# Two mixture-of-experts passes on one core: VectorE's tile loop as one line of steps, with a table for each step

## The chip, the core and the metric

The kernel runs on one NeuronCore of a Trainium2 chip: one TensorE (PE), one VectorE (DVE), one ScalarE (ACT), one GpSimd (POOL), one SyncE (SP) that only issues transfers, and the core's 16 DMA engines. The metric is the device time of one execution, in microseconds (us), as the median of several runs; lower is better.

## The reference, cut to what matters

A block of a network: half a mixture of experts, attention over the 16 heads of each token, and the same half mixture of experts again. 4096 tokens of 1024 floats, 32 experts, four of them per token. In all of it the numbers are 32-bit floats.

```python
x = x + 0.5 * ffn(layernorm(x), gate_w, up_w, down_w, topk_idx, topk_weight)
x = x + attention(layernorm(x), wq, wk, wv, wo, inv_freq)
x = x + 0.5 * ffn(layernorm(x), gate_w, up_w, down_w, topk_idx, topk_weight)

def ffn(x, ...):                       # x: 4096 x 1024
    xs = x[tok_sorted]                 # a row for every pair of token and expert, sorted by expert
    g = ragged_dot(xs, gate_w)         # per expert 1024 -> 512
    u = ragged_dot(xs, up_w)           # per expert 1024 -> 512
    o = ragged_dot(silu(g) * u, down_w)   # per expert 512 -> 1024
    y = zeros.at[tok_sorted].add(o * weight)
```

## The kernel before, in words

**Stages.** `routing` sorts the pairs of token and expert into tiles of 128 rows, so that a tile has one expert, and leaves small tables (the expert of each tile, the tokens of its rows, their weights). `moe("m1", ...)` is the first mixture, `scores_pass` and `values_pass` are the attention, `moe("m2", ...)` is the second mixture. Only the two calls of `moe` and the end of `routing` are touched. Of 160 possible tiles a run of these inputs uses 132 in either mixture: each expert has four of them, some have five. Loops run over all 160, and `when(used > ...)` skips the rest.

**What a tile does.** Every matmul is made of three of a shorter type (`three_pass`): an operand is split into a high part, which ACT rounds (`hi`), and a rest, which DVE subtracts (`lo`); PE multiplies high by high, high by rest and rest by high. For tile n, PE runs `up(n)`, then `down(n-1)`, then turns the product `mid` of tile n on its side (L809, four small matmuls into `m_ps_m`), then `gate(n+1)`. ACT applies silu to the gate's result (L866), rounds the turned `mid` to `m_hi` (L858) and the next rows to `m_x_hi` (L847). DVE multiplies silu by up (L951, `m_mid`), makes the rests `m_m_lo` (L955) and `m_x_lo` (L935), turns the gathered rows (L930, `m_xt`), and adds the weighted result to the rows of sums (L941, `accumulate`). POOL gathers the next rows (L718), and moves the sums: after `accumulate` it scatters them (L731), waits for that, and loads the next tile's (L726).

**What an expert needs.** Its gate, up and down weights (2 MB each) come in as they lie in memory, into `nat_gate_down` (gate and down share it) and `nat_up`. DVE turns them in 32 by 32 blocks into `turned_gate_down` and `turned_up` (`turn`, L916, four instructions each), ACT makes the high parts (`hi`, L842), DVE the rests (`lo`, L922). There is one set of finished weights, so an expert's are made while the one before is finishing. In m1 the turned down weights are also stored to memory (`turned_down_weights`), and the next turn of gate waits for that store (`down_moved`); m2 loads them instead of turning them again. SP issues these transfers on one queue, each after a wait for the turn that frees its buffer.

**What sets DVE's order.** Every engine runs its program in order. In each tile DVE and ACT read one table twice (`by_switch`, L642: does the next tile begin an expert, does this one) and branch to one of four bodies. In the last tile of an expert DVE makes the rests of the next gate and up, and in m1 turns the next down. In the first tile of an expert it does the tile's own steps, then the rests of down, the turn of the next gate and the turn of the next up, one after the other. The loop body holds two tiles, since the row buffers (`xg`, `x_hi`, `x_lo`) are two separate tensors each and their number is fixed in the code.

## Time and profile before

| | |
|---|---|
| median of 3 runs | 7495.26 us (7482.37 to 7495.97) |
| the profiled execution, its own time | 7489.16 us |
| its span in the trace | 7487.5 us |
| PE busy | 6864.5 us (92%) |
| DVE busy | 4244.2 us (57%) |
| ACT busy | 2323.5 us (31%) |
| POOL busy | 1897.6 us (25%) |
| m1, by the first and last m_hi of ACT | 224.2 to 2778.9 us |
| m2, by the same | 5034.5 to 7458.1 us |

A busy time is the union of an engine's instructions. PE's matmuls overlap one another, so that 92% says that something is nearly always in it, not that it is at its peak. What PE waits for, and in which stage, is in the view of waits; an idle engine that nobody waits for costs nothing. PE's clock has two levels, 1.2 and 2.4 GHz; the granted clock of a stretch is told as a share of the higher one.

### The profile page before, as it was taken

What the parts mean: (1) busy time and instruction counts of PE and PEld (TensorE: products, weight loads), DVE (VectorE), ACT (ScalarE), POOL (GpSimd) and SP (SyncE); (2) the same over time, 40 slices, a digit from 0 to 9 for tenths busy, and PEclk for the clock granted to TensorE, in tenths of its full rate; (3) what the DMA queues carried; (4) which work ended last, traced back from release to release, by engine and by line L of the source; (5) the groups of instructions that cost most, each with busy time, mean ns of one, the idle gap of its engine ahead of it and who ended that gap; (6) DMA issues with size and microseconds to landing.
All of it is one profiled execution on the core that took longest, in us unless ns stands there. A gap on an engine that the chain in (4) does not pass through costs nothing. (4 is left out here: it accounts for less than half of the span.)

```text
span 7487.5 us, 109772 instructions
## 1 busy us (share of the span) xinstructions
PE 6864.5 (92%) x32880; PEld 5469.7 (73%) x32881; DVE 4244.2 (57%) x5782; ACT 2323.5 (31%) x3591; POOL 1897.6 (25%) x2164
## 2 busy tenths in 40 slices
PE   4799999999999978999997999969999999999997
PEld 2577777777777766888876777757777777777776
DVE  8565565556566646666664433435555555555554
ACT  5222222222222214555553222222223222232221
POOL 0333333333333330000000000013434334333333
PEclk9899999999999988999998999989999999999999
DMA  8777777767878752111102232256566665656663
GB/s 293 177 191 177 183 191 178 181 170 191 190 179 195 183 139 81 46 48 45 50 35 109 106 112 101 104 135 167 164 166 168 161 163 165 168 165 172 166 179 114
DMA packets 608797, 1105.34 MB, mean 148 GB/s; under 512 B 45538, under 2 KB 447458, under 8 KB 596192
## 3 DMA queue, kind: packets, MB, share of 16 engines
q1 hardware_dynamic: 462432, 663.04, 36.6%
q0 software_dynamic: 127872, 408.00, 17.6%
q10 hardware_dynamic: 18432, 33.56, 1.2%
q8 instruction: 29, 0.48, 0.0%
q14 instruction: 32, 0.26, 0.0%
HBM read 825.51 MB, written 306.18 MB: 151 GB/s over the span
## 5 line engine op out<-in xcount | busy, mean ns | idle before, releaser
L718 POOL DMA_INDIRECT m_xg<-normalized_rows,m_x_at x1080 | 1137.9, 1054 | 474.5 <-issue 256.4
L77 PE MATMUL m_ps_g<-m_w_hi,m_x_hi 128*128 128x512 f32 x2112 | 899.7, 426 | 94.8 <-DVE m_x_lo L935 77.3
L858 ACT CAST m_m_hi<-m_ps_m 128x512 fp32r<-128x512 f32 x266 | 155.9, 586 | 2641.5 <-PE m_ps_m L809 2641.5
L78 PE MATMUL m_ps_g<-m_w_lo,m_x_hi 128*128 128x512 f32 x2112 | 871.8, 413 | 0.0
L79 PE MATMUL m_ps_g<-m_w_hi,m_x_lo 128*128 128x512 f32 x2112 | 868.6, 411 | 0.0
L77 PE MATMUL m_ps_o<-m_w_hi,m_m_hi 128*128 128x512 f32 x2112 | 841.4, 398 | 15.7 <-DVE m_w_lo L922 7.9
L79 PE MATMUL m_ps_o<-m_w_hi,m_m_lo 128*128 128x512 f32 x2112 | 840.3, 398 | 0.0
L78 PE MATMUL m_ps_o<-m_w_lo,m_m_hi 128*128 128x512 f32 x2112 | 840.0, 398 | 0.0
L79 PE MATMUL m_ps_u<-m_w_hi,m_x_lo 128*128 128x512 f32 x2112 | 838.5, 397 | 0.0
L77 PE MATMUL m_ps_u<-m_w_hi,m_x_hi 128*128 128x512 f32 x2112 | 838.1, 397 | 0.0
L78 PE MATMUL m_ps_u<-m_w_lo,m_x_hi 128*128 128x512 f32 x2112 | 837.8, 397 | 0.0
L955 DVE TENSOR_TENSOR m_m_lo<-m_ps_m,m_m_hi 128x512 fp32r<-128x512 f32 x266 | 184.0, 692 | 974.0 <-ACT m_m_hi L858 973.8
L714 POOL COPY m_x_at<-x_rows_at 128x4 int32 (+1 forms) x270 | 61.7, 229 | 2399.0 <-POOLq L161 2369.8
L951 DVE TENSOR_TENSOR m_mid<-m_mid,m_ps_u 128x512 f32<-128x512 f32 x266 | 181.8, 684 | 836.6 <-PE m_ps_u L79 835.9
L922 DVE TENSOR_TENSOR m_w_lo<-m_turned_gate_down,m_w_hi 128x1024 fp32r<-128x1024 f32 x512 | 592.0, 1219 | 80.9 <-ACT m_w_hi L842 80.7
L77 PEld LDWEIGHTS m_ps_g<-m_w_hi,m_x_hi 128*128 128x128 f32 x2112 | 422.0, 200 | 207.5 <-DVE m_x_lo L935 78.3
L842 ACT CAST m_w_hi<-m_turned_gate_down 128x1024 fp32r<-128x1024 f32 x512 | 498.9, 1049 | 72.1 <-DVE m_turned_gate_down L916 55.9
L916 DVE STREAM_TRANSPOSE m_turned_gate_down<-m_nat_gate_down 128x1024 f32<-128x1024 f32 x392 | 452.7, 1212 | 95.8 <-DMA turned_down_weights<-m_turned_gate_down 73.9
L79 PEld LDWEIGHTS m_ps_g<-m_w_hi,m_x_lo 128*128 128x128 f32 x2112 | 419.9, 199 | 103.6
L78 PEld LDWEIGHTS m_ps_g<-m_w_lo,m_x_hi 128*128 128x128 f32 x2112 | 421.6, 200 | 90.2
L77 PEld LDWEIGHTS m_ps_o<-m_w_hi,m_m_hi 128*128 128x128 f32 x2112 | 399.7, 189 | 112.7 <-DVE m_w_lo L922 8.4
L79 PEld LDWEIGHTS m_ps_o<-m_w_hi,m_m_lo 128*128 128x128 f32 x2112 | 399.7, 189 | 97.3
(258 smaller groups left out, 12438.0 us busy)
## 6 DMA issues: line engine op xcount, KB each, us to landing
m_nat_gate_down<-n_L_ffn_gate_weight_dram SPq DMA_DIRECT2D x264, 512.0 KB
m_nat_up<-in_L_ffn_up_weight_dram SPq DMA_DIRECT2D x264, 512.0 KB, 14.2
m_nat_gate_down<-n_L_ffn_down_weight_dram SPq DMA_DIRECT2D x128, 512.0 KB, 10.6
turned_down_weights<-m_turned_gate_down SPq DMA_DIRECT2D x32, 2048.0 KB, 18.3
m_turned_gate_down<-turned_down_weights SPq DMA_DIRECT2D x32, 2048.0 KB, 8.8
attention_weights<-s_prob_t ACTq DMA_DIRECT2D x128, 256.0 KB, 2.4
v_prob_t<-attention_weights SPq DMA_DIRECT2D x32, 1024.0 KB, 5.7
m_xg<-normalized_rows,m_x_at POOLq DMA_INDIRECT x1080, 4.0
```

Of the source, the lines that this page charges most:

```text
L77: nc.tensor.matmul(out, x_hi, w_hi, start=start, stop=False)
L78: nc.tensor.matmul(out, x_hi, w_lo, start=False, stop=False)
L79: return nc.tensor.matmul(out, x_lo, w_hi, start=False, stop=stop)
L714: nc.gpsimd.tensor_copy(x_at[t.par][:], self.x_rows_at[:, :, bass.ds(t.n, 1)].rearrange("p b o -> p (b o)")).then_inc(x_at_set, 1)
L718: nc.gpsimd.indirect_dma_start(xg[t.par][:, b * 256:(b + 1) * 256], None, self.xn.rearrange("n (a h) -> (n a) h", a=4), bass.IndirectOffse ...
L842: nc.scalar.copy(w_hi[:, block_of(kind, i), :].rearrange("p k w -> p (k w)"), turned_pair(kind, i)).then_inc(hi_done[kind], 1)
L858: nc.scalar.copy(m_hi[:].rearrange("p k t -> p (k t)"), ps_m[:]).then_inc(mhi_done, 1)
L916: nc.vector.transpose(dst, src).then_inc(turned_done[kind], 1)
L922: nc.vector.tensor_tensor(w_lo[:, block_of(kind, i), :].rearrange("p k w -> p (k w)"), turned_pair(kind, i), hi.bitcast(F32), ALU.subtract ...
L951: nc.vector.tensor_tensor(by_block(mid), by_block(mid), by_column(ps_u), ALU.mult).then_inc(mid_done, 1)
L955: nc.vector.tensor_tensor(m_lo[:].rearrange("p k t -> p (k t)"), ps_m[:], m_hi[:].rearrange("p k t -> p (k t)").bitcast(F32), ALU.subtract ...
```

## The change

- `routing` makes four tables in place of one, each with an entry for every tile: the expert to work on, or 99 for nothing. `HERE`: this tile is the first of an expert. `LATE`: the next tile is the first of an expert, and this one is not. `ALONE`: the next is first, and this one too (a one-tile expert). `AFTER`: the tile before was the first of an expert, and this one is not.
- DVE's tile is written once, as a line of steps. Each step that belongs to weights reads its own table (`found`) and is skipped where the entry is 99. The loop takes one tile per turn; the row buffers are one tensor each, and the half is picked by a register.
- The turns of the next expert's weights lie in three tiles: up in the first tile of an expert, between `mid` and `accumulate`; gate in the second, between `m_x_lo` and `mid`; down (m1) in the last, as before. `accumulate` and the rests of down stand ahead of `m_m_lo`, where they stood behind it.
- ACT is written as a line too: the high parts of down come before `m_hi`, where they came behind it, and it waits for `down(n-1)` in every tile.
- SP's loop begins at another point, so that its waits come in the new order of the turns. In m1 it issued the loads of down and of up together, and later gate's with the store; now gate's load and the store are followed by up's load, and then by down's.

What DVE does in the first tile of an expert in m1, before: the end of the row that the branch for a first tile runs after `accumulate`. `m_nat_...` are the weights as loaded, `m_turned_...` the turned ones.

```order
L922 TENSOR_TENSOR m_w_lo<-m_turned_gate_down,m_w_hi 128x1024
L899 ISA
L904 REGISTER_ALU
L906 REGISTER_ALU
L916 STREAM_TRANSPOSE m_turned_gate_down<-m_nat_gate_down 128x16x2x32 x4
L916 STREAM_TRANSPOSE m_turned_up<-m_nat_up 128x16x2x32 x4
```

The same engine and tile now, behind `mid` and up to `accumulate`:

```order
L655 ISA
L655 TENSOR_LOAD tile_tables
L655 ISA x2
L662 COMPARE_AND_BRANCH
L911 ISA
L920 REGISTER_ALU
L928 STREAM_TRANSPOSE m_turned_up<-m_nat_up 128x16x2x32 x4
L662 UNCONDITIONAL_BRANCH
L665 UNCONDITIONAL_BRANCH
L961 ISA
L963 ISA
L963 SCALAR_TENSOR_TENSOR m_sums<-m_ps_o,slot_weight,m_sums 128x1024
```

The turn of up moved from the end of the tile to a place ahead of `accumulate`, behind a read of its table and a branch.

The second place is the second tile of an expert, on the same engine. Before, it is a tile without weights:

```order
L935 TENSOR_TENSOR m_x_lo<-m_xt,m_x_hi 128x1024
L949 REGISTER_ALU
L951 TENSOR_TENSOR m_mid<-m_mid,m_ps_u 128x512
L955 TENSOR_TENSOR m_m_lo<-m_ps_m,m_m_hi 128x512
L927 ISA
L930 STREAM_TRANSPOSE m_xt<-m_xg 128x4x8x32
```

Now, between `m_x_lo` and what leads to `mid`:

```order
L957 TENSOR_TENSOR m_x_lo<-m_xt,m_x_hi 128x1024
L655 ISA
L655 TENSOR_LOAD tile_tables
L655 ISA x2
L662 COMPARE_AND_BRANCH
L911 ISA
L916 REGISTER_ALU
L918 REGISTER_ALU
L928 STREAM_TRANSPOSE m_turned_gate_down<-m_nat_gate_down 128x16x2x32 x4
L662 UNCONDITIONAL_BRANCH
L665 UNCONDITIONAL_BRANCH
```

The turn of gate moved one tile on, to a place ahead of that tile's `mid`.

The diff, cut to its core:

```diff
+                here, late, alone, after = (same[:, k, :] for k in range(4))
+                link(nc.vector.tensor_tensor(here[:, 1:TILES], te[:, 1:TILES], te[:, 0:TILES - 1], ALU.is_equal))
+                link(nc.vector.scalar_tensor_tensor(here[:, 1:TILES], here[:, 1:TILES], float(OLD), te[:, 1:TILES],
                                                     ALU.mult, ALU.max))
-                link(nc.vector.tensor_copy(self.switch, same[SWITCH_AT:W, :]))
+                link(nc.vector.memset(here[:, 0:1], 0.0))
+                link(nc.vector.tensor_scalar(opens[:], here, float(E), float(OLD), ALU.is_lt, ALU.mult))
+                nc.vector.tensor_tensor(late[:, 0:TILES], here[:, 1:TILES + 1], opens[:, 0:TILES], ALU.max)
+                link(nc.vector.tensor_tensor(after[:, 1:TILES], here[:, 0:TILES - 1], opens[:, 1:TILES], ALU.max))
+                link(nc.vector.tensor_scalar(opens[:], opens[:], -1.0, float(OLD), ALU.mult, ALU.add))
+                link(nc.vector.tensor_tensor(alone[:, 0:TILES], here[:, 1:TILES + 1], opens[:, 0:TILES], ALU.max))
+                for k in range(2):
+                    at = slice((k + 1) * SWITCH_AT, (k + 1) * SWITCH_AT + 1)
+                    link(nc.vector.tensor_copy(self.tables[k], same[at, 2 * k:2 * k + 2, :].rearrange("p k t -> p (k t)")))
...
-            xg = [sb(f"xg{b}", [P, D]) for b in range(2)]
+            xg = sb("xg", [P, 2, D])
             xt = sb("xt", [P, DB, P])
-            x_hi = [sb(f"x_hi{b}", [P, DB, P], F32R) for b in range(2)]
-            x_lo = [sb(f"x_lo{b}", [P, DB, P], F32R) for b in range(2)]
+            x_hi = sb("x_hi", [P, 2 * DB, P], F32R)
+            x_lo = sb("x_lo", [P, 2 * DB, P], F32R)
...
+            HERE, LATE, ALONE, AFTER = range(4)
+            def entry(eng, table, n):
+                return eng.value_load(self.tables[table // 2][0:1, bass.ds(table % 2 * (TILES + 1) + n, 1)], min_val=0,
+                                      max_val=OLD)
...
+            def found(eng, table, n, body):
+                e = entry(eng, table, n)
+                when(eng, e < E, lambda: body(e))
...
-                def expert(e, e_next):
+                def expert(e, e_next, e_after):
                     if keeps:
-                        load_after(GATE, e, DOWN, e)
-                        load_after(UP, e, UP, e_next)
                         load_after(DOWN, e, GATE, e_next)
                         sp.dma_start(kept_rows(e), turned_gd[:]).then_inc(down_moved, 16)
+                        load_after(UP, e_next, UP, e_after)
+                        load_after(GATE, e_next, DOWN, e_next)
                     else:
-                        load_after(GATE, e, GATE, e_next)
-                        load_after(UP, e, UP, e_next)
                         sp.wait_ge(lo_done[GATE], e * PAIRS + PAIRS)
                         sp.dma_start(turned_gd[:], kept_rows(e)).then_inc(down_moved, 16)
-                with sp.Fori(0, E - 1) as j:
-                    expert(j, j + 1)
-                expert(E - 1, E - 1)
+                        load_after(UP, e_next, UP, e_after)
+                        load_after(GATE, e_next, GATE, e_after)
...
+                    def next_parts(e):
+                        hi(GATE, e)
+                        act.wait_ge(gu_done, t.n + 1)
+                        hi(UP, e)
+                    if not last:
+                        x_parts(At(t.n + 1, None, 1 - t.par))
+                    act.wait_ge(gate_done, t.n + 1)
+                    if not first:
+                        act.wait_ge(mt_done, t.n)
+                    nc.scalar.activation(by_block(mid), by_column(ps_g), ACT.Silu).then_inc(silu_done, 1)
+                    if first:
+                        hi(DOWN, 0)
+                    else:
+                        found(act, LATE, t.n, next_parts)
+                        act.wait_ge(down_done, t.n)
+                        found(act, HERE, t.n, lambda e: hi(DOWN, e))
+                    act.wait_ge(mt_done, t.n + 1)
+                    nc.scalar.copy(m_hi[:].rearrange("p k t -> p (k t)"), ps_m[:]).then_inc(mhi_done, 1)
+                    found(act, ALONE, t.n, next_parts)
...
+                def turn_x(n, first=False):
+                    dve.wait_ge(xg_in[0], (n >> 1) * 64 + 64)
+                    if not first:
+                        dve.wait_ge(xg_in[1], ((n + 1) >> 1) * 64)
+                        dve.wait_ge(xlo_done, n)
+                    def turn_half(par):
+                        nc.vector.transpose(xt[:].rearrange("p k (b s) -> p b k s", s=Q),
+                                            xg[:, par, :].rearrange("p (b k r) -> p b k r", b=4, r=Q)).then_inc(xt_done, 1)
+                    if isinstance(n, int):
+                        turn_half(n % 2)
+                    else:
+                        when(dve, (n & 1) < 1, lambda: turn_half(0), lambda: turn_half(1))
+                def x_parts(n):
+                    at = bass.ds((n & 1) * DB, DB)
...
-                def tile(t, last=False):
-                    first = isinstance(t.n, int) and t.n == 0
-                    def middle():
-                        dve.wait_ge(silu_done, t.n + 1)
-                        dve.wait_ge(gu_done, t.n + 1)
-                        nc.vector.tensor_tensor(by_block(mid), by_block(mid), by_column(ps_u), ALU.mult).then_inc(mid_done, 1)
-                    def middle_lo():
-                        dve.wait_ge(mhi_done, t.n + 1)
-                        nc.vector.tensor_tensor(m_lo[:].rearrange("p k t -> p (k t)"), ps_m[:],
-                                                m_hi[:].rearrange("p k t -> p (k t)").bitcast(F32),
-                                                ALU.subtract).then_inc(mlo_done, 1)
-                        if not last:
-                            turn_x(At(t.n + 2, t.half + 1, t.par))
-                        if not first:
-                            accumulate(t.n - 1)
-                    def body(e_next, e_down):
-                        if not last:
-                            x_parts(At(t.n + 1, None, 1 - t.par))
-                        if e_down is None:
-                            if e_next is not None:
-                                lo(GATE, e_next)
-                            middle()
-                            if e_next is not None:
-                                lo(UP, e_next)
-                            middle_lo()
-                            if e_next is not None:
-                                turn(DOWN, e_next)
-                        else:
-                            middle()
-                            middle_lo()
-                            if first:
-                                turn(DOWN, 0)
-                            lo(DOWN, e_down)
-                            turn(GATE, e_down + 1)
-                            turn(UP, e_down + 1)
-                            if e_next is not None:
-                                lo(GATE, e_next)
-                                lo(UP, e_next)
-                                turn(DOWN, e_next)
-                    by_switch(dve, t, body)
+                def tile(n, last=False):
+                    first = isinstance(n, int) and n == 0
+                    if not last:
+                        x_parts(n + 1)
+                    if not first:
+                        found(dve, AFTER, n, lambda e: turn(GATE, e + 1))
+                        found(dve, LATE, n, lambda e: lo(GATE, e))
+                    dve.wait_ge(silu_done, n + 1)
+                    dve.wait_ge(gu_done, n + 1)
+                    nc.vector.tensor_tensor(by_block(mid), by_block(mid), by_column(ps_u), ALU.mult).then_inc(mid_done, 1)
+                    if first:
+                        turn(DOWN, 0)
+                        turn(UP, 1)
+                        lo(DOWN, 0)
+                    else:
+                        found(dve, LATE, n, lambda e: lo(UP, e))
+                        found(dve, HERE, n, lambda e: turn(UP, e + 1))
+                        accumulate(n - 1)
+                        found(dve, HERE, n, lambda e: lo(DOWN, e))
+                    dve.wait_ge(mhi_done, n + 1)
+                    nc.vector.tensor_tensor(m_lo[:].rearrange("p k t -> p (k t)"), ps_m[:],
+                                            m_hi[:].rearrange("p k t -> p (k t)").bitcast(F32),
+                                            ALU.subtract).then_inc(mlo_done, 1)
+                    if not last:
+                        turn_x(n + 2)
+                    if not first and keeps:
+                        found(dve, LATE, n, lambda e: turn(DOWN, e))
+                    def alone(e):
+                        turn(GATE, e)
+                        lo(GATE, e)
+                        lo(UP, e)
+                        turn(DOWN, e)
+                    found(dve, ALONE, n, alone)
...
+                with dve.Fori(1, TILES - 1) as n:
+                    when(dve, used > n - 1, lambda: tile(n))
```

## Rows read from the trace of the kernel before

**Rows 1.** Waits of PE in m1, 300 to 2820 us: total, times, longest.
```profile
PE m_ps_m L809 <- DVE m_mid L951: 169.1, 31, 5.9
```
**Rows 2.** Waits of PE in m2, 5060 to 7480 us.
```profile
PE m_ps_m L809 <- DVE m_mid L951: 75.9, 32, 5.6
```
**Rows 3.** Line L858, one per tile: durations in ns, first and last start; m1.
```profile
L858 ACT CAST m_m_hi<-m_ps_m x133: 585/586/590, 224.2 to 2778.9; 128x512 fp32r<-128x512 f32 x133
```
**Rows 4.** The same line in m2.
```profile
L858 ACT CAST m_m_hi<-m_ps_m x133: 585/586/588, 5034.5 to 7458.1; 128x512 fp32r<-128x512 f32 x133
```
**Rows 5.** ACT's timeline, m1, around an expert's first tile: start, duration [idle <-releaser].
```profile
1434.70 0.59 ACT L858 CAST m_m_hi<-m_ps_m 128x512 fp32r<-128x512 f32 x1 [2.17 <-PE m_ps_m L809]
...
1452.01 0.59 ACT L858 CAST m_m_hi<-m_ps_m 128x512 fp32r<-128x512 f32 x1 [11.01 <-PE m_ps_m L809]
1452.49 3.90 ACT L842 CAST m_w_hi<-m_turned_gate_down 128x1024 fp32r<-128x1024 f32 x4
...
1475.05 0.58 ACT L858 CAST m_m_hi<-m_ps_m 128x512 fp32r<-128x512 f32 x1 [16.76 <-PE m_ps_m L809]
...
1493.69 0.59 ACT L858 CAST m_m_hi<-m_ps_m 128x512 fp32r<-128x512 f32 x1 [11.00 <-PE m_ps_m L809]
```
**Rows 6.** DVE's timeline in the same first tile and the two behind it.
```profile
1446.01 0.69 DVE L951 TENSOR_TENSOR m_mid<-m_mid,m_ps_u 128x512 f32<-128x512 f32 x1 [2.04 <-PE m_ps_u L79]
...
1455.64 1.28 DVE L941 SCALAR_TENSOR_TENSOR m_sums<-m_ps_o,slot_weight,m_sums 128x1024 f32<-128x1024 f32 x1 [1.17 <-DMA m_sums<-after_first_moe,m_sums_at]
1456.84 4.62 DVE L922 TENSOR_TENSOR m_w_lo<-m_turned_gate_down,m_w_hi 128x1024 fp32r<-128x1024 f32 x4
1463.01 4.62 DVE L916 STREAM_TRANSPOSE m_turned_gate_down<-m_nat_gate_down 128x1024 f32<-128x1024 f32 x4 [1.55 <-DMA turned_down_weights<-m_turned_gate_down]
1467.56 4.58 DVE L916 STREAM_TRANSPOSE m_turned_up<-m_nat_up 128x1024 f32<-128x1024 f32 x4
...
1473.17 0.68 DVE L951 TENSOR_TENSOR m_mid<-m_mid,m_ps_u 128x512 f32<-128x512 f32 x1
...
1477.44 1.24 DVE L941 SCALAR_TENSOR_TENSOR m_sums<-m_ps_o,slot_weight,m_sums 128x1024 f32<-128x1024 f32 x1
...
1496.07 1.24 DVE L941 SCALAR_TENSOR_TENSOR m_sums<-m_ps_o,slot_weight,m_sums 128x1024 f32<-128x1024 f32 x1
```
**Rows 7.** A short stretch behind PE's wait: busy, granted clock (PEclk), DMA share, GB/s.
```profile
1475.00:1478.00 3.00, 2.92 (x9) 2.36 (x9) 2.33 (x3) 1.04 (x2) 0.00 (x0) 0.61 1.22 203
```
**Rows 8.** Line L642, the table reads of DVE's sequencer: ns, min/median/max.
```profile
L642 DVEq TENSOR_LOAD <-tile_tables x530: 298/303/321, 214.3 to 7448.7; - x177
```
**Rows 9.** DVE's timeline across a turn of the loop, with two reads, m2.
```profile
5619.29 1.28 DVE L941 SCALAR_TENSOR_TENSOR m_sums<-m_ps_o,slot_weight,m_sums 128x1024 f32<-128x1024 f32 x1 [0.32 <-DMA m_sums<-out_dram,m_sums_at]
5621.54 1.26 DVE L935 TENSOR_TENSOR m_x_lo<-m_xt,m_x_hi 128x1024 fp32r<-128x1024 f32 x1 [0.97 <-issue]
```
**Rows 10.** Waits of DVE in m1, 300 to 2820 us.
```profile
DVE m_turned_gate_down L916 <- DMA turned_down_weights<-m_turned_gate_down: 59.7, 31, 2.4
```
**Rows 11.** POOL's timeline in the last, first and second tile of rows 5.
```profile
1444.83 1.00 POOL L726 DMA_INDIRECT m_sums<-after_first_moe,m_sums_at  x1 [0.82 <-POOL m_sums_at L723]
...
1479.60 1.43 POOL L731 DMA_INDIRECT after_first_moe<-m_sums,m_sums_at  x1 [8.35 <-DVE m_sums L941]
1490.03 0.18 POOL L723 COPY m_sums_at<-slot_rows 128x2 int32 x1 [8.99 <-DMA after_first_moe<-m_sums,m_sums_at]
```
**Rows 12.** ACT's timeline at the start of m1.
```profile
261.95 0.58 ACT L858 CAST m_m_hi<-m_ps_m 128x512 fp32r<-128x512 f32 x1 [27.44 <-PE m_ps_m L809]
```
**Rows 13.** DVE's timeline at the start of m1.
```profile
226.63 4.58 DVE L916 STREAM_TRANSPOSE m_turned_gate_down<-m_nat_gate_down 128x1024 f32<-128x1024 f32 x4
...
249.91 4.62 DVE L916 STREAM_TRANSPOSE m_turned_gate_down<-m_nat_gate_down 128x1024 f32<-128x1024 f32 x4 [14.19 <-DMA turned_down_weights<-m_turned_gate_down]
```
**Rows 14.** ACT's timeline at the start of m2.
```profile
5050.60 3.88 ACT L842 CAST m_w_hi<-m_turned_gate_down 128x1024 fp32r<-128x1024 f32 x4 [15.50 <-DMA m_turned_gate_down<-turned_down_weights]
...
5068.45 0.58 ACT L858 CAST m_m_hi<-m_ps_m 128x512 fp32r<-128x512 f32 x1 [12.53 <-PE m_ps_m L809]
```

94 lines of the change are left out of this document (32 added, 62 removed).

## The prediction

> **What bounds the kernel now.** The first view to read is the busy shares: PE is busy for 92% of the span, so a gain can only come from time in which PE waits or runs at its lower clock. The second is the period of a tile, which line L858 gives, since ACT rounds one `m_hi` per tile right behind PE's turn of `mid`. In the middle of m1 a tile without a switch takes 1452.01 - 1434.70 = 17.31 us [rows 5], and there PE waits for nothing: this is its matmul time. The tile in which an expert begins takes 1475.05 - 1452.01 = 23.04 us, and the one behind it 18.64 us, which is 7.06 us above two plain ones [rows 5].
>
> The third view, PE's waits by stage, names the cause: PE's turn of `mid` waits for DVE's `m_mid`, 169.1 us in 31 waits in m1 and 75.9 us in 32 in m2 [rows 1, 2]. DVE's timeline shows why. In the first tile it runs `accumulate`, the rests of down (4.62 us), then the turn of gate (4.62 us), which in m1 has waited for the store of down, then the turn of up (4.58 us), and only then the next `mid`, at 1473.17 [rows 6]. The wait alone isn't the whole loss. In the 3 us behind such a wait the granted clock is 0.61, so most of that stretch ran at the 1.2 GHz level, after PE had stood idle [rows 7]; that is the longer tile behind the switch.
>
> How much is there in all? From the first `m_hi` of m1 to the last are 2778.9 - 224.2 = 2554.7 us [rows 3]. These are 132 steps; 131 plain tiles and a shorter last step (two thirds of a tile and a little, 11.75 us) would take 2279, so 276 us are lost. In m2 it is 7458.1 - 5034.5 = 2423.6 us [rows 4], so 145 us. The first step is a case by itself. In m1 it takes 37.7 us, to 261.95 [rows 3, 12], and in m2 33.9 us, to 5068.45 [rows 4, 14]: 20.4 and 16.6 us above a plain tile. What is left over 31 switches is 255.6 us in m1 (8.2 each) and 128.3 us in m2 (4.1 each).
>
> **The change part by part.** Times in a switch are counted from T, the start of PE's turn of `mid` in an expert's first tile, 0.6 us ahead of `m_hi` (1451.4 in [rows 5]). PE wants the next `mid` at T + 17.3, and `m_m_lo` for its next `down`, two thirds of a tile on, at T + 11.6.
>
> *The first tile, m2.* `mid` starts at T - 5.4 (1446.01 [rows 6]) and lasts 0.7. Then come the two table reads, `LATE` (skipped) and `HERE` (taken). The nearest row for a read is a stretch with two reads and a turn of the loop: 5621.54 - 5619.29 = 2.25 us from one instruction to the next [rows 9]; I take 1.0 us for each read with its branch, of which the load itself is 0.303 [rows 8]. So the turn of up runs from T - 3.3 to T + 1.3. `accumulate` takes 1.25 to T + 2.5. ACT makes the high parts of down in 3.9 us [rows 5], from T + 1.1 to T + 5.0, with DVE's rests (4.62 [rows 6]) close behind, to T + 7.1. `m_m_lo` ends at T + 7.7, 3.9 us ahead of its need, and `m_xt` at T + 8.9. `m_x_hi` and `m_x_lo` follow, to T + 11.4. With `AFTER` read beneath them, the turn of gate ends at T + 16.0 and `mid` at T + 16.6. That is 0.75 us ahead of PE: the wait of m2 goes, and with it the low clock behind it. Priced at nothing: turn of up (hidden by the 5.4 us that PE still works at up and down of the tile) and the order of `m_m_lo`. If that cover went, each us would cost one per switch. **m2: -128.**
>
> *m1.* The turn of gate there also waits for the store. Before, this wait was 59.7 us in 31 [rows 10], 1.93 each; in [rows 6] it is 1.55 and the turn starts at T + 11.6, so on average it starts at T + 12.0. The turn of down that feeds the store ends about 0.4 earlier against its tile now, since `accumulate` no longer stands between. So the gate's turn starts at T + 11.6 to 12.5, and `mid` ends at T + 16.8 to 17.7: up to 0.4 us late. I take 0.2, 6 us in all. PE's idle time is then too short to be worth a low clock. **m1: -255.6 + 6 = -249.**
>
> *The start.* In m1 the first store lands 18.7 us after the first turn of down ends (226.63 + 4.58 to 249.91 [rows 13]). This turn now stands right behind `mid`, 3.2 us earlier, and after the store only gate's turn and `mid` follow, no longer up's turn: 249.9 - 3.2 + 4.6 + 0.5 = 251.8 for the second `mid` against 260.7. **-8.9.** In m2 the start waits for the load of the kept down rows (15.50 us [rows 14]), which the change hardly moves: **-1.**
>
> *Added work.* The line has six reads in m2 and seven in m1, some 6 to 7 us of DVE's sequencer in each tile. DVE's own work in a plain tile is some 5 us (five instructions of 0.7 to 1.25 [rows 6]), together 12 of 17.3, so they are hidden in plain tiles, and in switch tiles they are in the schedule above. ACT's three reads (3 us) lie in waits of 11 us [rows 5]. `routing` gains eight or nine small instructions on DVE, which ends that stage. No row shows these; the 128x512 ones of [rows 6] with 0.7 us bound them at 6 us, nothing at 0; I take **+3**, since they are smaller. At the ends `accumulate` stands a little earlier, **-1**; skipping unused tiles one at a time hides behind POOL.
>
> *Sum:* -128 - 249 - 9 - 1 + 3 - 1 = -385, against the profiled execution 7489.2 - 385 = 7104; the median stands 6.1 above this execution, so **7110 us**.
>
> A number of the skill beside a row: the load of a table entry takes 0.303 us of DVE's sequencer [rows 8]. The Trainium skill, page "DMA: Bandwidth & Descriptors", section "Latency and other measured facts", gives about 600 ns as the floor of such a load; by it the reads of the first tile would be some 0.9 us longer (an estimate for three reads), the cover in m2 would be gone, and some 5 us would stay there. The row is of this kernel and half as long, so it decides.
>
> **The rivals.**
>
> *A. The forecast:* both stalls go, 7110.
>
> *B. The store lands later.* SP now issues up's load right behind the store, and PE's faster pace packs the same bytes into less time. Each us by which gate's turn starts past T + 12.2 is paid 31 times, with the lower clock behind it. At 3 us late, some 4.4 us of the 8.2 come back in each switch of m1: 7110 + 31 x 4.2 = 7240. For it: 203 GB/s stand in [rows 7] right where these transfers run. Against it: what is behind the store on the queue was issued later, and before, the load of up stood ahead of gate's load and the store.
>
> *C. The reads don't hide.* If each read costs 1 us more than I take in the first tile, the 0.75 us of cover is gone and 2 us are late in each switch of both stages: 62 x 2 = 124, about 7235. Against it: [rows 9] already bounds a read at about 1.0 us.
>
> *D. Slower: the loop of the sums.* POOL scatters the sums, waits, and loads the next; `accumulate` now stands ahead of `m_m_lo`, so that a late load stops PE, which it couldn't before. Beside weight transfers both legs are long in places: scatter 1.43 + 8.99 = 10.4 us from 1479.60, which is 0.9 after the `accumulate` of 1477.44 to 1478.68 [rows 6, 11]; copy to load 1.0; load 1444.83 to the `accumulate` that waited for it at 1455.64, 10.8 [rows 6, 11]; `accumulate` 1.25. Together 24.4 us against a tile of 17.3, 7.1 us late for each tile. An expert's weights are 8 MB of transfers in m1 and 6 in m2, at 203 GB/s some 41 and 31 us, 2.4 and 1.8 tiles: 17 and 13 us late. The point from which it decides is 9.7 us, the distance from `accumulate` in time to `m_m_lo` too late. Past it 7 us in m1 and 3 in m2 stop PE, with the lower clock behind them some 9.5 and 4.5, against 8.2 and 4.1 that are won: about 31 x 1.7 = 53 slower, less 9 for the start, near 7535. Against it: the long scatter of 1479.60 was followed by an `accumulate` at 1496.07 that waited for nothing, so its load took under 5 us [rows 6, 11]. Both long legs don't fall in one loop there, and in the calm stretch a loop has several us to spare.
>
> *E. Nothing moves:* another wait, such as the gathered rows, stands right behind the one removed. PE waits for none of it in [rows 1, 2], so it is unlikely.
>
> **How the numbers follow.** A 0.74, B 0.13, C 0.05, D 0.05, E 0.03. Within A the ends are: all of the m1 store in time, no cost in routing and a start that gains a little more, 7110 - 6 - 3 - 5, and some tens of us for switches in which two delays meet. Low end: 7085, which also takes in a plain tile a tenth of a us shorter for up to 130 tiles. High end: 7215, which takes in half of B and C. About 0.2% (15 us) is what a measurement of this kernel can tell from no change. Faster 0.92 (A, B, C), the same 0.03 (E), slower 0.05 (D).
>
> **What the profile after would show.** Right: PE's waits for `m_mid` below 10 us in each of m1 and m2; the span between first and last `m_hi` near 2297 in m1 and 2294 in m2; the granted clock over both stages near its upper level; gate's turn in the second tile starting T + 11.4 to 12.5, and in m1 still ended by the store. B: that same wait with several us, in m1 alone. C: idle time of DVE put down to issue ahead of the gate's turn, in both stages. D: `accumulate` waiting for the load of the sums and PE waiting for `m_m_lo`. The forecast is wrong if PE waits at another place of the tile: for `m_x_lo`, for the rests of gate, or for the sums.

## The result, and the profile after

The changed kernel takes 7310.25 us (four runs, 7308.6 to 7315.91) against 7494.26 us: a ratio of 0.9759, with a 95% interval from 0.9742 to 0.9776. That is 184 us faster. The forecast was 385 us faster, 7110, and its range ended at 7215. The sign was right and the size was not.

Where the gain lies is read off PE's turn of `mid`, by its first and last start in each stage (ACT's `m_hi` won't do for the start of a stage any more, since it now stands behind the high parts of down). Before, m1 and m2:

```profile
L809 PEld LDWEIGHTS m_ps_m<-ident,m_mid x532: 137/142/232, 223.6 to 2778.4; 128*128 128x128 f32 x178
L809 PEld LDWEIGHTS m_ps_m<-ident,m_mid x532: 137/141/232, 5033.8 to 7457.7; 128*128 128x128 f32 x178
```

The same after:

```profile
L830 PEld LDWEIGHTS m_ps_m<-ident,m_mid x532: 137/141/231, 225.8 to 2735.7; 128*128 128x128 f32 x178
L830 PEld LDWEIGHTS m_ps_m<-ident,m_mid x532: 138/141/143, 4988.6 to 7278.6; 128*128 128x128 f32 x178
```

m2 went from 2424 to 2290 us, and m1 only from 2555 to 2510. PE's waits say the same. In m2 the row of [rows 2] is gone. In m1 (300 to 2760 us) the row of [rows 1] is still there, VectorE's wait for the store has grown from 59.7 [rows 10] to 157.1 us, and a wait of VectorE for the sums stands above both. That wait before:

```profile
DVE m_sums L941 <- DMA m_sums<-after_first_moe,m_sums_at: 71.0, 55, 3.0
```

And the three after (total, times, longest):

```profile
DVE m_sums L963 <- DMA m_sums<-after_first_moe,m_sums_at: 490.6, 62, 10.2
DVE m_turned_gate_down L928 <- DMA turned_down_weights<-m_turned_gate_down: 157.1, 31, 6.3
PE m_ps_m L830 <- DVE m_mid L976: 130.6, 38, 5.3
```

DVE's timeline of one switch in m1 shows how they hang together (start, duration, idle before and its releaser); it answers to [rows 6]. PE turns `mid` of the last tile at 763.12, of the first tile at T = 781.28 and of the second at 803.35:

```profile
750.83 1.28 DVE L963 SCALAR_TENSOR_TENSOR m_sums<-m_ps_o,slot_weight,m_sums 128x1024 f32<-128x1024 f32 x1 [9.60 <-DMA m_sums<-after_first_moe,m_sums_at]
...
755.54 1.23 DVE L957 TENSOR_TENSOR m_x_lo<-m_xt,m_x_hi 128x1024 f32 x1 [1.68 <-ACT m_x_hi L868]
757.83 4.63 DVE L934 TENSOR_TENSOR m_w_lo<-m_turned_gate_down,m_w_hi 128x1024 fp32r<-128x1024 f32 x4 [1.07 <-ACT m_w_hi L863]
...
762.98 4.63 DVE L934 TENSOR_TENSOR m_w_lo<-m_turned_up,m_w_hi 128x1024 fp32r<-128x1024 f32 x4
...
770.47 4.59 DVE L928 STREAM_TRANSPOSE m_turned_gate_down<-m_nat_gate_down 128x1024 f32<-128x1024 f32 x4
...
777.77 4.62 DVE L928 STREAM_TRANSPOSE m_turned_up<-m_nat_up 128x1024 f32<-128x1024 f32 x4 [1.00 <-issue]
...
798.10 4.62 DVE L928 STREAM_TRANSPOSE m_turned_gate_down<-m_nat_gate_down 128x1024 f32<-128x1024 f32 x4 [5.62 <-DMA turned_down_weights<-m_turned_gate_down]
802.65 0.65 DVE L976 TENSOR_TENSOR m_mid<-m_mid,m_ps_u 128x512 f32<-128x512 f32 x1
810.06 1.29 DVE L963 SCALAR_TENSOR_TENSOR m_sums<-m_ps_o,slot_weight,m_sums 128x1024 f32<-128x1024 f32 x1 [6.76 <-DMA m_sums<-after_first_moe,m_sums_at]
```

Read it from the top. In the tile ahead of the last one `accumulate` waits 9.6 us for its sums. So it starts 5.7 us behind PE's turn of `mid` (745.13); in the first tile, where it need not wait, it starts 1.0 us behind it. Everything behind it on VectorE is late with it: the rows, `m_x_lo`, the rests of gate (757.8), and so the rests of up and the turn of down, which ends at 775.1. From there the store takes until 798.1, and the turn of gate waits for it. The turn of up, the part of the change that this switch was built around, is in time. POOL shows what the sums wait for, in the first tile of the same switch (scatter, copy of the row numbers, load; [rows 11] before):

```profile
784.49 1.09 POOL L752 DMA_INDIRECT after_first_moe<-m_sums,m_sums_at  x1 [2.75 <-DVE m_sums L963]
798.72 0.18 POOL L744 COPY m_sums_at<-slot_rows 128x2 int32 x1 [13.14 <-DMA after_first_moe<-m_sums,m_sums_at]
799.71 1.00 POOL L747 DMA_INDIRECT m_sums<-after_first_moe,m_sums_at  x1 [0.81 <-POOL m_sums_at L744]
```

The scatter lands 14 us after its issue, and the load behind it is waited for until 810.06. Over this stretch the DMA share (the last but one column) is 1.10 without a break:

```profile
779.00:823.00 44.00, 39.26 (x168) 31.09 (x167) 22.22 (x22) 8.05 (x10) 10.04 (x14) 0.96 1.10 246
```

In the switch of [rows 5] before, there were two bursts with a pause of 5 us between, and a load of the sums (1464.51) was issued in that pause:

```profile
1446.00:1462.00 16.00, 16.00 (x72) 12.94 (x71) 8.35 (x8) 5.93 (x7) 4.94 (x6) 1.00 1.09 298
1462.00:1467.00 5.00, 5.00 (x23) 4.03 (x22) 3.99 (x4) 0.00 (x0) 1.86 (x4) 1.00 0.19 29
1468.00:1494.00 26.00, 20.84 (x87) 16.33 (x86) 10.77 (x11) 2.55 (x4) 6.41 (x8) 0.93 1.11 213
```

The 31 switches of m1 agree: before, the mean DMA share from T + 12 to T + 16 was 0.08, after, 1.04. Whether the lost pause is what makes the sums late is asked below (runs 2 and 5).

In m2 the forecast's schedule can be laid beside the rows, T = 5504.41:

```profile
5500.89 4.63 DVE L928 STREAM_TRANSPOSE m_turned_up<-m_nat_up 128x1024 f32<-128x1024 f32 x4 [1.15 <-issue]
...
5515.53 4.62 DVE L928 STREAM_TRANSPOSE m_turned_gate_down<-m_nat_gate_down 128x1024 f32<-128x1024 f32 x4
5520.07 0.65 DVE L976 TENSOR_TENSOR m_mid<-m_mid,m_ps_u 128x512 f32<-128x512 f32 x1
```

The turn of up runs from T - 3.5 to T + 1.1 (forecast T - 3.3 to T + 1.3), `mid` ends at T + 16.3 (T + 16.6), 1.0 us ahead of PE. The sums are late in m2 too: VectorE's wait for them there (5060 to 7480 us) went from 10.5 to 320.9 us. PE lost nothing by it: m2 has no turn of down and no store behind that wait (run 4 below puts the turn there, and m2 loses 59 us). The forecast did not see this wait in m2 either; that it did no harm there was luck.

Means over the 31 switches of m1, from the same timelines (the row of the store holds VectorE's whole time from one turn to the other); "end of the turn of down" is counted from PE's turn of `mid` in the last tile:

| | before | after |
|---|---|---|
| end of the turn of down | 8.8 | 11.0 |
| from there to the turn of gate (the store) | 20.5 | 23.0 |
| the turn of gate starts | T + 12.0 | T + 16.3 |
| PE waits for `mid` | 5.5 | 4.1 |
| the switch tile, the tile behind it | 22.9, 19.9 | 21.5, 19.5 |

### The profile page after: what moved, and what is told of

It reads as the page before. It is cut to its first block and busy times, and to the rows that moved or that the text cites. A ratio compares the mean times of both kernels' runs of the same rounds, so it can differ in the third digit from the quotient of the medians.

```text
span 7307.9 us, 118786 instructions
## 1 busy us (share of the span) xinstructions
PE 6804.5 (93%) x32880; PEld 5419.1 (74%) x32881; DVE 4245.4 (58%) x5789; ACT 2310.5 (32%) x3591; POOL 1856.2 (25%) x2164
## 3 DMA queue, kind: packets, MB, share of 16 engines
q0 software_dynamic: 127872, 408.00, 18.5%
## 5 line engine op out<-in xcount | busy, mean ns | idle before, releaser
L77 PE MATMUL m_ps_g<-m_w_hi,m_x_hi 128*128 128x512 f32 x2112 | 881.9, 418 | 94.4 <-DVE m_x_lo L957 80.6
L78 PE MATMUL m_ps_g<-m_w_lo,m_x_hi 128*128 128x512 f32 x2112 | 856.5, 406 | 0.0
L79 PE MATMUL m_ps_g<-m_w_hi,m_x_lo 128*128 128x512 f32 x2112 | 853.1, 404 | 0.0
L963 DVE SCALAR_TENSOR_TENSOR m_sums<-m_ps_o,slot_weight,m_sums 128x1024 f32<-128x1024 f32 x264 | 336.2, 1274 | 883.6 <-DMA m_sums<-after_first_moe,m_sums_at 495.9
L735 POOL COPY m_x_at<-x_rows_at 128x4 int32 (+1 forms) x270 | 85.7, 317 | 2430.9 <-POOLq L161 2182.6
L868 ACT CAST m_x_hi<-m_xt 128x1024 fp32r<-128x1024 f32 x268 | 281.5, 1050 | 1197.6 <-DVE m_xt L946 1197.6
L957 DVE TENSOR_TENSOR m_x_lo<-m_xt,m_x_hi 128x1024 f32 (+1 forms) x268 | 327.2, 1221 | 356.0 <-ACT m_x_hi L868 353.7
## 6 DMA issues: line engine op xcount, KB each, us to landing
m_nat_gate_down<-n_L_ffn_gate_weight_dram SPq DMA_DIRECT2D x264, 512.0 KB, 11.6
```

The lines of the kernel that those rows point to most:

```text
L77: nc.tensor.matmul(out, x_hi, w_hi, start=start, stop=False)
L78: nc.tensor.matmul(out, x_hi, w_lo, start=False, stop=False)
L79: return nc.tensor.matmul(out, x_lo, w_hi, start=False, stop=stop)
L735: nc.gpsimd.tensor_copy(x_at[t.par][:], self.x_rows_at[:, :, bass.ds(t.n, 1)].rearrange("p b o -> p (b o)")).then_inc(x_at_set, 1)
L868: nc.scalar.copy(x_hi[:, t.par * DB:(t.par + 1) * DB, :], xt[:]).then_inc(xhi_done, 1)
L957: nc.vector.tensor_tensor(x_lo[:, at, :], xt[:], x_hi[:, at, :].bitcast(F32), ALU.subtract).then_inc(xlo_done, 1)
```

## The experiments

All are edits of the changed kernel; the diffs are cut to their core. m1 and m2 are from first to last turn of `mid`; a line of plain tiles with the usual first and last step would be about 2290. The kernel before was measured again beside each run, with medians from 7490 to 7503 us, so differences of some 15 us between runs of different rounds say nothing.

| run | median us | ratio to before [95%] | m1 | m2 |
|---|---|---|---|---|
| changed kernel | 7310 | 0.976 [0.974, 0.978] | 2510 | 2290 |
| 1 sums at the tile's end | 7364 | 0.983 [0.982, 0.985] | 2544 | 2309 |
| 2 up's load held | 7325 | 0.978 [0.977, 0.980] | 2528 | 2291 |
| 3 both | 7380 | 0.985 [0.984, 0.987] | 2559 | 2308 |
| 4 no store | 7197 | 0.961 [0.959, 0.962] | 2343 | 2349 |
| 5 loads swapped | 7320 | 0.975 [0.974, 0.977] | 2517 | 2291 |
| 6 rests of down first | 7348 | 0.979 [0.978, 0.981] | 2509 | 2325 |
| 7 both | 7352 | 0.980 [0.978, 0.982] | 2514 | 2328 |
| 8 no store, loads swapped | 7272 | 0.969 [0.968, 0.971] | 2379 | 2376 |
| 9 sums apart in m1 | 7131 | 0.952 [0.950, 0.953] | 2335 | 2291 |
| 10 turns put back | 7571 | 1.011 [1.009, 1.012] | 2647 | 2413 |
| 11 three more reads | 7462 | 0.996 [0.994, 0.997] | 2580 | 2374 |
| 12 sums in their old place | 7308 | 0.975 [0.973, 0.977] | 2484 | 2311 |
| 13 no store, old place | 7349 | 0.981 [0.980, 0.983] | 2416 | 2421 |
| 14 no weights loaded in m1 | 7139 | 0.952 [0.951, 0.954] | 2334 | 2291 |
| 15 reads first | 7335 | 0.978 [0.976, 0.980] | 2516 | 2310 |
| 16 no store, reads first | 7229 | 0.965 [0.963, 0.967] | 2353 | 2359 |
| 18 no store, shorter loop | 7141 | 0.954 [0.952, 0.955] | 2310 | 2321 |
| 19 shorter loop | 7265 | 0.969 [0.968, 0.971] | 2473 | 2281 |

**1 to 4: order on VectorE, or the queue?** The edits: `accumulate` behind the turn of down (1); the load of up held until the store has landed (2); both (3); no store at all, so that m2 turns down again (4).

```diff
 # 2
                         sp.dma_start(kept_rows(e), turned_gd[:]).then_inc(down_moved, 16)
+                        sp.wait_ge(down_moved, e * 16 + 16)
                         load_after(UP, e_next, UP, e_after)
 # 4
-            keeps, kept = routing is not None, routing is None
+            keeps, kept = True, False
-                        sp.dma_start(kept_rows(e), turned_gd[:]).then_inc(down_moved, 16)
-                                dve.wait_ge(down_moved, e * 16)
```

> The changed kernel with accumulate moved to the end of the tile (behind m_m_lo, the turn of the rows and the turn of down). In m1 the changed kernel's turn of down ends 11.0 us after PE's turn of mid in the last tile (8.8 before), its store has landed 23.0 us later (20.5 before), and gate's turn starts at T + 16.3 (12.0 before), so that PE waits 4.1 us in each of 31 switches. Theory S (sums): accumulate waits for late sums and everything behind it on VectorE, the turn of down too, is late; then here the turn of down ends by 8.3, gate's turn starts near T + 13.6, PE waits 1.5, and 31 x (2.6 and about 1 for the lower clock) = 110 us go: 7200. Theory Q (queue): the store lands late because the load of up now follows right behind it; then the store takes as much longer as it starts earlier, gate's turn stays near T + 16, and the time near 7290.

> The changed kernel with the load of up held on SP until the store of down has landed (m1 only). Theory Q: the store takes 20.5 us again, gate's turn starts near T + 13.8, PE waits 1.6 for each switch, about 100 us go: 7210; where the transfers of the sums were slowed by the same load, the turn of down is earlier too and more goes. Theory S alone: the store's time stays at 22 to 23 and the turn of down at 11.0: 7280 to 7310.

> Both edits: accumulate at the end of the tile, and the load of up held until the store has landed. S and Q together: turn of down by 8.3, store 20.5, gate's turn T + 11.5 to 12, PE's wait in m1 below 0.5 for each switch, 7110 to 7130. If only one of them acts, the time is that of the better of the two runs before. If neither acts (a third cause), 7290 to 7310.

> The store of the turned down weights is gone: m2 loads down as it lies in memory and turns it again, as m1 does, so each expert moves 6 MB in either stage. All theories: in m1 gate's turn no longer waits, PE's waits for mid in m1 go below 20 us in all, from first to last turn of mid 2290 to 2310 in m1. S expects that late sums remain in m1 (waits of accumulate of some hundred us) without stopping PE. m2 gets 4.6 us more of VectorE for each expert in its last tile: unchanged within 10 us, if that is hidden as in m1: 7095 to 7120. Rival: the turn of down in m2 delays the turns behind it, 2 us or more for each switch, 7170.

Run 2: from the turn of down to the turn of gate it took 22.7 us rather than 23.0. From issue to landing the store took 20.1 us against 20.4, and 16.2 in run 3 against 16.6 in run 1. So up's load behind it is not what lengthens it, and theory Q falls. Run 1: the turn of down did end at 8.0, as S wanted, but the time rose, because PE cannot start the next `down` until `accumulate` has emptied its result, and with `accumulate` that late (T + 13.7 in the first tile) PE now waited there. Gate's turn, behind `accumulate` on VectorE, started at T + 17.2 although the store had landed. PE's waits of run 1 in m1:

```profile
PE m_ps_o L77 <- DVE m_sums L963: 148.6, 60, 5.6
PE m_ps_m L830 <- DVE m_mid L976: 4.0, 3, 1.4
```

So this order on VectorE only changes who waits for late sums. Run 3, for which S and Q together gave 7110 to 7130, was the slowest of the four. Run 4 took PE's wait in the switch tile away (17.3 us, a plain tile) and is 113 us faster than the changed kernel, but 77 us slower than the slow end of its forecast. Its m1 is still 53 us above a plain line, its m2, which now turns down as well, became 59 us longer than in the changed kernel, and `accumulate` in m1 waited 498 us (from 300 us on) where it waited 491.

Runs 2 and 5 also put a pause back into the transfers. In run 2 the DMA share was 0.31 from 802 to 806 us, in the switch at T = 788.19. The sums were as late as before it (520.9 us in m1). The scatter landed only at 804.2, near the end of the pause, and the load behind it fell into the next burst. So a pause by itself does not cure the wait, and what the joined burst costs is not shown.

**5 to 8: move the transfers aside?** Down's load ahead of up's on SP's queue (5), the rests of down ahead of `accumulate` in the first tile (6), both (7), and 5 on top of 4 (8).

```diff
 # 5
-                        load_after(UP, e_next, UP, e_after)
                         load_after(GATE, e_next, DOWN, e_next)
+                        load_after(UP, e_next, UP, e_after)
 # 6
-                        accumulate(n - 1)
                         found(dve, HERE, n, lambda e: lo(DOWN, e))
+                        accumulate(n - 1)
```

> The changed kernel with two lines of SP's loop swapped in m1: the load of down (behind gate's turn, in the second tile) is issued ahead of the load of up, which so waits for gate's turn too. Theory L (loop of the sums): the load of up, which the changed kernel issues at T + 1.3, lies over the scatter of the first tile (13.8 us) and the load behind it (10.8 us); so accumulate waits 7.1 and 9.2 us in the two tiles behind the switch, and the turn of down ends at 11.0 after the turn of mid in the last tile rather than at 8.3. Holding up's load until the store had landed did not help, since it was released at T + 16.6, just ahead of the load of the sums at T + 17.6; here it comes later still. L expects the waits of accumulate in m1 to fall from 522 us to under 200, the turn of down to end by 9, gate's turn at T + 14, PE's wait at 1.7 for each switch, and some 31 x 3.4 = 105 us gone: 7205. If the load of up isn't what slows the sums: 7300 to 7330.

> The changed kernel with the rests of down ahead of accumulate in the first tile of an expert, as before the change (both still stand ahead of m_m_lo). Accumulate moves from T + 1.0 to about T + 5.5 and its scatter from T + 3.2 to T + 7.7 (T + 6.5 before). Theory R: the 0.5 MB of that scatter are in the window of the store and cost it the 2.5 us by which it lands later (23.0 rather than 20.5 us after the turn of down); then the store takes 20.5 to 21, gate's turn starts near T + 14, and about 31 x 3 = 90 us go: 7220. L alone: the sums come later by the 4 us of the move and the turn of down with them, 7310 to 7350.

> Both edits of the two runs before. L and R together: the turn of down ends by 9, the store takes 20.5, gate's turn starts at T + 12, PE's wait is below 0.5 for each switch, m1 from first to last turn of mid near 2310 (2509.7 changed, 2554.7 before): 7120. If only one holds, the better one's time.

> No store, down turned again in m2 (7197 us), with the load of down ahead of up's in both stages. Without the swap PE's wait for mid was already gone in m1, yet m1 and m2 took 2342.5 and 2349.4 us from first to last turn of mid, against 2290 of m2 in the changed kernel, and accumulate still waited 522 us in m1. L: these 50 to 60 us for each stage are the late sums; with the load of up out of their way the waits fall below 200, both stages take 2295 to 2305 and the whole 7100 to 7115. If not L: 7190 to 7205.

None of the four did what was hoped. In run 5 `accumulate`'s wait in the second tile went from 7.1 to 0.5 us (its load was issued in a pause: the DMA share was 0.31 from 805 to 810 us in the switch at T = 790.05), and in the tile behind it rose from 9.2 to 9.8: in all it fell from 491 to 321 us, where L wanted under 200. The loads had moved under the next loop of the sums, closer to the last tile, and the turn of down ended at 11.3, no earlier. Run 8 was 75 us slower than run 4. Run 6 shortened the store by 0.4 us and run 7 by 0.6, of the 2.5 in question, so a scatter 4.5 us later gives little of what theory R expects; run 12 below moves it further.

**9 and 14: the sums, and what makes them late.** In run 9 `accumulate` adds 880 of its 1024 columns into a buffer of its own, without a wait, while the transfers of the sums go on and POOL waits for them; the sums of m1 so lack every product. In run 14 the loads of the weights in m1 stop from the second expert to the one before the last, so that m1 works with the first experts' weights.

```diff
 # 9
+                        nc.vector.scalar_tensor_tensor(part[:], ps_o[:, 0:880], self.slot_w[:, bass.ds(n, 1)], part[:],
+                                                       ALU.mult, ALU.add).then_inc(added, 1)
 # 14
+                    if keeps and not isinstance(e_next, int):
+                        sp.sem_inc(nat_in[kind], 64)
+                    else:
                         load_nat(sp, kind, e_next)
```

> The changed kernel; in m1 accumulate adds its product to a small buffer of its own (880 of the 1024 columns, without a wait for the sums), while POOL goes on to load the rows of sums and to scatter them back unchanged in the same places: the transfers stay, VectorE's wait for them goes (m1's result is not the reference's). Accumulate waits 522 us for the sums in m1 of the changed kernel. Theory S (late sums hold up VectorE's chain: accumulate, m_m_lo, the turn of the rows, m_x_lo, the rests, the turn of down, the store, the turn of gate): the turn of down ends at 8.3 after the turn of mid in the last tile in place of 11.0, gate's turn starts near T + 13.3 (16.3), PE waits about 1.2 for each switch (4.1), no tile but the switch is longer than 17.31, and some 31 x 3.3 = 100 us go: 7205. Rival B (the transfers themselves, whoever waits for them): the store takes as long as before or longer, gate's turn stays past T + 15.5: 7280 to 7310.

> The changed kernel without the loads of gate, up and down in m1 from the second expert to the one before the last (the first ones' weights are used again, so m1's result is not the reference's); the store, the sums and the gathered rows move as they did. That the late sums cost the time is shown by the run that put them apart (7131); this run asks what makes them late. Theory W (the loads of the weights lie over them): the scatter in the first tile takes 4 to 6 us in place of 13.8, accumulate waits below 60 us in m1 in place of 522, the turn of down ends at 8.3, PE never waits, m1 from first to last turn of mid is 2290 to 2300, the whole 7085 to 7105. Rival P (POOL's own line: the four gathers issued ahead of each scatter, and the earlier accumulate): accumulate still waits 200 us or more, and the time stays above 7130.

m1 falls to 2335 and 2334 us. In run 9 the turn of down ends at 8.2 and gate's turn starts at T + 12.5; the store takes 21.7. The gain of 174 us in m1 is more than the 100 that S forecast. In run 14 the scatter of the first tile takes 3.4 us, and VectorE's wait for the sums falls from 491 to 21 us although the gathers of POOL go on. So the weights' loads make the sums late, and VectorE's wait for late sums, with all that hangs on it, is 174 us of m1. That run 14 gives nearly the same is partly chance: its store lands in 9.6 us in place of 20.4, its first step is 5.6 us shorter, and its turn of up starts 1.3 us later in each switch. VectorE's and PE's waits of run 9 in m1:

```profile
DVE m_turned_gate_down L931 <- DMA turned_down_weights<-m_turned_gate_down: 43.8, 31, 3.5
PEld m_ps_g L77 <- issue: 22.9, 31, 0.8
PE m_ps_m L833 <- DVE m_mid L984: 11.8, 15, 2.5
```

Some 45 us above a plain line are left in either run. PE's wait is 0.4 to 0.5 us for each switch there, in run 9 behind the store and in run 14 behind the late turn of up, and the tile behind it is 0.9 us longer. PE's timeline in run 14 shows what a short wait costs:

```profile
760.50 0.66 PE L833 MATMUL m_ps_m<-ident,m_mid 128*128 128x128 f32 x4 [0.32 <-DVE m_mid L979]
761.66 0.49 PE L77 MATMUL m_ps_g<-m_w_hi,m_x_hi 128*128 128x512 f32 x1 [0.50 <-issue]
```

After a wait of 0.3 us the granted clock stays at 1.00 (2.4 GHz), but the next `gate` starts 1.16 us behind the turn of `mid`, where it starts 0.36 behind it in a tile without a wait. The profile puts 0.5 us of that down to issue. Why PE needs it after a wait is not shown.

**10: the turns put back** into the first tile, one after the other behind the turn of the rows.

```diff
-                        found(dve, AFTER, n, lambda e: turn(GATE, e + 1))
-                        found(dve, HERE, n, lambda e: turn(UP, e + 1))
+                        found(dve, HERE, n, both)      # behind turn_x: turn(GATE, e + 1), turn(UP, e + 1)
```

> The changed kernel with the turns of gate and up put back into the first tile of an expert, one after the other behind the turn of the rows, as before the change; the line of steps, its tables and the rest stay. If the spread of the turns is what won m2: there the two turns end near T + 17.7, m_x_lo and mid follow, PE waits 2.4 us in each switch again with the lower clock behind it, and m2 goes from 2290 back to about 2417. m1 near 2540. The whole 7440 to 7470. If the line of steps or the place of accumulate won it, m2 stays below 2320.

m2 took 2413 us, so the spread of the turns is worth 123 us there, given the rest of the change. m1 took 2647, more than the 2555 before and than the 2540 forecast; VectorE waited 203.6 us there for the store and 232.6 us for the sums. The whole is 1.1% slower than before: without the spread, the rest of the change loses.

**11, 15 and 16: what the reads cost.** Three more reads ahead of the turn of gate (11); the reads made once, at the beginning of the tile (15), and the same without the store (16).

```diff
 # 11
+                        for _ in range(3):
+                            found(dve, ALONE, n, lambda e: None)
 # 15
+                        e_after, e_late, e_here = (entry(dve, k, n) for k in (AFTER, LATE, HERE))
```

> The changed kernel with three more reads of a table that finds nothing in each tile of VectorE, between m_x_lo and the read for the turn of gate. In m2 the changed kernel's mid of the second tile ends 1.0 us ahead of PE. At 1.0 us for a read with its branch, four reads take 4 us against 1.1 that m_x_lo hides: gate's turn comes 2.8 us later, PE waits 1.8 for each of 31 switches in m2, with a lower clock perhaps 2.5: 2290 to 2345 or 2370, the whole 7365 to 7390. At 0.5 us for a read, all is hidden: 7310. m1 has its wait for the store there and should not move much.

> The changed kernel with the three table reads of VectorE's tile made once at its beginning, ahead of m_x_lo, in place of six where they are used (four weigh in a switch); each step keeps its compare and branch. Three more reads put 2.4 us of idle time ahead of the turn of gate and made m1 70 us longer, so about 0.85 us for a read with its branch also in m1's chain. If the reads ahead of m_x_lo are hidden by the turn of the rows and ACT's m_x_hi (2.6 us), the chain in the last tile gets 1.5 to 2 us shorter: the turn of down ends near 9.5, gate's turn starts near T + 14.8, 31 x 2 = 60 us go: 7250. If they delay m_x_lo instead by as much: 7300 to 7320.

> No store (down turned again in m2, 7197 us) and the reads at the beginning of the tile. Without the store, late sums still made m1 and m2 53 and 60 us longer than a line of plain tiles. With a shorter chain in the last tile half of that goes: 7130 to 7160. If the reads only move: 7190 to 7205.

DVE's and PE's waits of run 11 in m2:

```profile
DVE m_turned_gate_down L928 <- issue: 65.2, 28, 2.4
PE m_ps_m L830 <- DVE m_mid L978: 42.5, 28, 2.9
```

Gate's turn came 2.4 us later, which is 1.4 past the cover of 1.0, and PE waited 1.5 for each switch: with the 1.1 us that `m_x_lo` hides, (2.4 + 1.1) / 4 = 0.88 us for a read with its branch. m1 rose by 70 us where little was expected: the tile ahead of the last one, where VectorE runs behind late sums, went from 17.5 to 19.2 us and the last from 17.7 to 18.4, so the chain has no cover there. Made first (15, 16), the reads gained nothing: in m2 of run 15 VectorE stood idle 323.3 us ahead of `m_x_lo` for issue, in place of 166.8 us for ACT. That idea fell.

**12, 13, 18 and 19: better versions.** `accumulate` in its old place, behind the turn of the rows (12, without the store 13); and on POOL the copy of the row numbers ahead of the scatter, so that the load follows the scatter 1 us sooner (19, without the store 18).

```diff
 # 18, 19
                 def body():
+                        place_sums(t)
                         scatter(t.n - 1, 1 - t.par)
                         load_sums(t)
```

> The changed kernel with accumulate back in the place it had before the change: behind m_m_lo and the turn of the rows, ahead of the turn of down. S by the order on VectorE alone: m_m_lo and the turn of the rows no longer wait for the sums, the turn of down ends near 9.5, gate's turn starts near T + 14.5, PE waits 2.3: 7240. But accumulate itself comes 2 us later in plain tiles and 7 later in the first, its scatter too, and the loop of the sums is the slow one beside the weights: then the sums are as late as with accumulate at the tile's end (7364), PE waits for accumulate, 7330 to 7370.

> The version without the store (7197 us) with the loop of the sums shortened on POOL: the row numbers of a tile's sums are copied into one of two small buffers ahead of the scatter of the tile before, not between that scatter and the load, so that the load is issued 1.0 us sooner after the scatter lands. If lateness of the sums is what the two stages still lose there (53 and 60 us above plain tiles), and it piles up over two or three loops behind each switch, 2 to 3 us less lateness halve it: 7140 to 7160. If the transfers only wait for each other (the load lands no sooner for being issued sooner): 7190 to 7205.

> The version without the store with accumulate in its old place, behind m_m_lo and the turn of the rows. With the store this moved m1 by -25 and m2 by +21 us. Without the store the late sums no longer hold the turn of rows and m_x_lo by 2 us, but come later themselves: 7170 to 7200 expected; above 7220 if the sums' loop decides here too.

> The changed kernel, with its store, and only POOL's line edited: the row numbers of the sums are copied ahead of the scatter of the tile before, so that the load is issued 1.0 us sooner after the scatter lands. S and W: two long loops lie behind each switch, so the sums are about 2 us less late in the second, the turn of down ends near 9.5 in place of 11.0, gate's turn starts near T + 14.8, and 31 x 1.5 to 2.5 us with the lower clock go: 7235 to 7265. If the load lands no sooner: 7300 to 7315. Without the store the same edit also made PE's plain tile 17.20 in place of 17.31 us, some 27 us over both stages that the sums don't explain; if that comes with POOL's edit, it is here too, and the time 27 lower: 7210 to 7240.

The old place of `accumulate` is worth nothing with the store (25 us less in m1, 21 more in m2) and costs 150 us without it. It does shorten the store: from the turn of down to the turn of gate it takes 20.8 us in run 12, and from issue to landing 18.5, where the changed kernel has 20.4 and the kernel before 18.3. The shorter loop brings 56 us without the store and 45 with it. Not all of this is the sums: the plain tile of PE is 17.20 us in both, in place of 17.31, which is some 27 us. What is left, 29 and 18 us, goes the way of the theory, but the turn of down moved only from 11.0 to 10.8 and not to 9.5. Run 18 is the fastest version that leaves nothing out, 0.954 of before.

## Why the prediction was wrong, point by point

- **m2, -128: right.** Measured 2424 to 2290, 134 less, of which 3 are the start's. Every turn stands within 0.3 us of the schedule, and the cover was 1.0 us where 0.75 was worked out.
- **Start of m1, -9; routing, +3: right.** The second turn of `mid` comes 28.7 us behind the first in place of 37.2 (8.5 less), and the first one 2.2 us later.
- **m1, -249: wrong, and the whole miss.** Measured -37 beside the start. The step that failed is "the turn of down that feeds the store ends about 0.4 earlier against its tile now, since `accumulate` no longer stands between". It ends 2.2 us later (11.0 against 8.8), since `accumulate` now waits for late sums ahead of the chain that leads there, a wait for which the sum had no term; with the store 2.5 us longer and the last tile 0.4 longer, gate's turn starts at T + 16.3 and not at T + 11.6 to 12.5. Of the 212 us missed, run 9 puts 174 to VectorE's wait for the sums and what hangs on it.
- **"PE's idle time is then too short to be worth a low clock"** was right of the clock and wrong of the price: a wait of 0.3 us cost another 0.8 between the turn of `mid` and the next `gate`, at the full clock. 31 x (0.4 + 0.9) = 40 us is nearly the rest of the miss; 6 were allowed.
- **Rival B** had the right place (gate's turn waits for the store) and the wrong cause: with the load of up held, 0.3 us of 2.5 came back. With the sums apart the store was 1.3 us shorter, and with `accumulate` in its old place (run 12) 2.2, so most of its delay goes with where the sums' transfers fall; which of them slows it stays open.
- **Rival C** was as far off as thought: 0.88 us for a read with its branch, 1.0 assumed. The load in it took 0.303 us before [rows 8] and 0.312 (median) on VectorE after. The floor of about 600 ns that the Trainium skill gives ("DMA: Bandwidth & Descriptors", section "Latency and other measured facts") is not what this engine shows.
- **Rival D** named the mechanism, legs of 10 to 14 us in the loop of the sums, and excused it by one loop of before in which a long scatter met a short load. That loop lay at the end of a burst. After the change `accumulate` waits 6.8 and 8.9 us in the second and third tile, where it waited 0.0 and 1.1 before. The change also joins two bursts into one of 44 us, but a pause put back did not cure it (run 2), so what part that has is open. The place was wrong too. The lateness of at most some 7 us never reached the 9.7 at which `m_m_lo` stops PE. In the tile ahead of the last one `accumulate` even starts 4.1 us behind PE's turn of `mid` on average, hardly later than the 4.0 of before; new is that `m_m_lo`, the turn of the rows and so the whole line to the turn of down stand behind it.

## What to carry to other kernels

When steps are moved earlier, list the transfers that they release, and lay them over every other transfer that someone waits for. A wait that is moved ahead of other work on an in-order engine is paid by the last step of that line, even if the step right behind it has slack; m2, where nothing tight stood at the end, paid nothing for its late sums. When reordering only moves a wait from one engine to another, take bytes away or a step out of the loop (runs 4, 18 and 19).

## Not expected of the hardware

The 0.5 MB scatter of the sums took 3.4 us to land where the weights' loads were left out (run 14), and in the first tile of an expert some 14 us beside the loads and the store. And the plain tile of PE, 72 matmuls, took 17.20 us in runs 18 and 19, in which POOL's line was edited, and 17.31 in all others; run 13, on the same chip as 18, was at 17.30. Why is open.
